# Graph convolution in two passes: relations and products by three slots, one TensorE count per six aggregates

### Which function is being tuned?

```python
# layer 0
msg = t1[src] + feat[src] * feat[dst] @ W2
msg = msg / scale[:, None]
agg = jax.ops.segment_sum(msg, dst, num_segments=n)
...
# layer 1
h_src = h_hc[src]
r_uv = r_hc[edge_type]
m = clifford_linear(h_src * r_uv, msg_w, msg_b)
m = m * gate[:, :, None]
m = m * norm[:, None, None]
h_agg = jax.ops.segment_sum(m, dst, num_segments=num_nodes)
h_out = clifford_linear(h_hc + h_agg, upd_w, upd_b)
```

### Which lines change?

Counts: of the aggregates only each sixth, and the last of a pass, counts up `s_mm`; those who wait on it wait for the sixth that covers what they need. The ring runs on over blocks (slot n in tile n mod 18). `sel` has three thirds instead of two halves. First pass: TensorE does seven aggregates, then the seven moves of the group before; VectorE writes the seven `to_s` and signals, then the seven `to_q` and signals on `s_tq`; ScalarE copies the places out one group later. Second pass: PSUM is one tensor, and relations use two sets of three banks; three slots' relations have one signal, one VectorE instruction multiplies the three slots (3 x 257 elements), and its one signal releases three aggregates. Relations are two triples ahead. `tmp` and `gprod` move into `both`, to make room for the third of `sel`.

```diff
@@ -32,12 +32,16 @@
 PER = E // NP
 GROUPS = PER // GRAN
 RG = 18
+
+MM = 6
+MMS = -(-SLOTS // MM)
 SG = 7
 SPB = C // SG
 RB = 3
 RANKS = -(-NB // RB)
+TRIPLES = -(-SLOTS // 3)
 RK = 4
 RP = R // RK
 HT = H // P
@@ -136,9 +140,9 @@
         work = sb("work", [P, 11604])
         srci = sb("srci", [P, SLOTS], I32)
         dstf = sb("dstf", [P, SLOTS])
-        both = sb("both", [P, 4 * 2 * D])
+        both = sb("both", [P, 12 * D])
         typ = sb("typ", [P, SLOTS], F16)
-        sel = both[:, 0:2 * SG * P].rearrange("p (h j e) -> p h j e", h=2, e=P)
+        sel = both[:, 0:3 * SG * P].rearrange("p (h j e) -> p h j e", h=3, e=P)
         zst = both[:, 0:4 * D].rearrange("p (r d) -> p r d", r=2)
         zts = both[:, 4 * D:8 * D].rearrange("p (r d) -> p r d", r=2)
         acc = accf[:, :].rearrange("p (b w) -> p b w", w=W)
@@ -240,7 +244,7 @@
         relb = sb("relb", [P, 3, RK, DW + 1], BF16)
         tid = sb("tid", [P, RK])
         gw = sb("gw", [P, D])
-        gprod = sb("gprod", [P, 2, D])
+        gprod = both[:, 10 * D:12 * D].rearrange("p (r d) -> p r d", r=2)
         gb = sb("gb", [P, 1])
         glog = sb("glog", [P, RK])
@@ -257,7 +261,7 @@
         mbs = sb("mbs", [P, D])
         ubs = sb("ubs", [P, D])
         pidx = sb("pidx", [P, 1])
-        tmp = sb("tmp", [P, 2, D])
+        tmp = both[:, 8 * D:10 * D].rearrange("p (r d) -> p r d", r=2)
         st = sb("st", [P, NB, 6])
         mean = sb("mean", [P, NB])
         rstd = sb("rstd", [P, NB])
@@ -311,11 +315,10 @@
         thr = sb("thr", [P, 1])
         need = sb("need", [P, 1])
-        psE = ctx.enter_context(nc.psum_tensor("psE", [P, 4, 512], F32))
-        psT = ctx.enter_context(nc.psum_tensor("psT", [P, 2, 512], F32))
-        psY = ctx.enter_context(nc.psum_tensor("psY", [P, 2, 512], F32))
-
-        psR = [psT[:, 0, :], psT[:, 1, :], psY[:, 0, :], psY[:, 1, :]]
+        ps = ctx.enter_context(nc.psum_tensor("ps", [P, 8, 512], F32))
+        psE, psT, psY = ps[:, 0:4, :], ps[:, 4:6, :], ps[:, 6:8, :]
+
+        psR = [ps[:, 2:5, :], ps[:, 5:8, :]]
         s_const = sem("s_const")
         s_pool = sem("s_pool")
@@ -433,11 +437,18 @@
         block = ctx.enter_context(nc.Block())
-        def loads(layer, b, k):
-
-            r = k % RG
-            per = 2 if r + RG < C else 1
-            return (layer * NB + b) * per + k // RG + 1
+        def loads(layer, n):
+
+            r = n % RG
+            return layer * -(-(SLOTS - r) // RG) + n // RG + 1
+
+        def summed(n):
+
+            return n // SLOTS * MMS + -(-(n % SLOTS) // MM)
+
+        def slots_of(q):
+
+            return 3 * q, min(3, SLOTS - 3 * q)
         def blocks_of(r):
             return min(RB, NB - RB * r)
@@ -556,16 +567,11 @@
                                pattern=[[-1, P]], channel_multiplier=1).then_inc(s_const, 1)
             def gathers(layer, table):
-                for b in range(NB):
-                    for k in range(C):
-                        if k >= RG:
-                            pool.wait_ge(s_mm, layer * SLOTS + C * b + k - RG + 1)
-                        elif b > 0:
-                            last = k + RG if k + RG < C else k
-                            pool.wait_ge(s_mm, layer * SLOTS + C * (b - 1) + last + 1)
-                        n = C * b + k
-                        pool.indirect_dma_start(gath[:, k % RG, :], None, table, bass.IndirectOffsetOnAxis(
-                            ap=srci[:, n:n + 1], axis=0)).then_inc(s_g[k % RG], 16)
+                for n in range(SLOTS):
+                    if n >= RG:
+                        pool.wait_ge(s_mm, summed(layer * SLOTS + n - RG + 1))
+                    pool.indirect_dma_start(gath[:, n % RG, :], None, table, bass.IndirectOffsetOnAxis(
+                        ap=srci[:, n:n + 1], axis=0)).then_inc(s_g[n % RG], 16)
             any_drop = pool.alloc_register("any_drop_pool")
@@ -665,33 +671,37 @@
             def relations(q):
-                b, k = q // C, q % C
-                if q >= 4:
-                    pe.wait_ge(s_po, q - 3)
-                n = SPB * b + k // SG
-                if k % SG == 0:
-                    pe.wait_ge(s_oht, n + 1)
-                mine = [(c, at + k % SG - first) for c, first, size, at in visits(n) if first <= k % SG < first + size]
-                for c, at in mine:
-                    for part in range(3):
-                        ins = nc.tensor.matmul(psR[q % 4][:, 0:DW], oht[0:RP, n % 2, at, :], relb[0:RP, part, c, 0:DW],
-                                               start=((c, part) == (mine[0][0], 0)),
-                                               stop=((c, part) == (mine[-1][0], 2)))
+                n0, many = slots_of(q)
+                if q >= 2:
+                    pe.wait_ge(s_po, q - 1)
+                for n in range(n0, n0 + many):
+                    g, i = n // SG, n % SG
+                    pe.wait_ge(s_oht, g + 1)
+                    mine = [(c, at + i - first) for c, first, size, at in visits(g) if first <= i < first + size]
+                    rows = psR[q % 2][:, n - n0, 0:DW]
+                    for c, at in mine:
+                        for part in range(3):
+                            ins = nc.tensor.matmul(rows, oht[0:RP, g % 2, at, :], relb[0:RP, part, c, 0:DW],
+                                                   start=((c, part) == (mine[0][0], 0)),
+                                                   stop=((c, part) == (mine[-1][0], 2)))
                 ins.then_inc(s_rel, 1)
-            def aggregate(layer, b, k):
-
+            def aggregate(layer, n):
+
+                b, k = n // C, n % C
                 if k == 0 and b >= 2:
                     pe.wait_ge(s_ev, layer * NB + b - 1)
                 if k % SG == 0:
-                    pe.wait_ge(s_sel, (layer * NB + b) * SPB + k // SG + 1)
+                    pe.wait_ge(s_sel, (layer * SLOTS + n) // SG + 1)
                 if layer == 0:
-                    pe.wait_ge(s_g[k % RG], 16 * loads(0, b, k))
-                else:
-                    pe.wait_ge(s_po, C * b + k + 1)
-                half = ((layer * NB + b) * SPB + k // SG) % 2
-                nc.tensor.matmul(psE[:, b % 2, 0:DW], sel[:, half, k % SG, :], gath[:, k % RG, 0:DW],
-                                 start=(k == 0), stop=(k == C - 1)).then_inc(s_mm, 1)
+                    pe.wait_ge(s_g[n % RG], 16 * loads(0, n))
+                elif n % 3 == 0:
+                    pe.wait_ge(s_po, n // 3 + 1)
+                third = (layer * SLOTS + n) // SG % 3
+                ins = nc.tensor.matmul(psE[:, b % 2, 0:DW], sel[:, third, k % SG, :], gath[:, n % RG, 0:DW],
+                                       start=(k == 0), stop=(k == C - 1))
+                if n % MM == MM - 1 or n == SLOTS - 1:
+                    ins.then_inc(s_mm, 1)
             def rank(r):
@@ -705,6 +715,7 @@
                 n = SPB * b + k // SG
                 if k % SG == 0:
+                    pe.wait_ge(s_tq, n + 1)
                     pe.wait_ge(s_t3, n + 1)
                 if k == 0 and b >= 2:
                     pe.wait_ge(s_so, b - 1)
@@ -716,20 +727,26 @@
             def first_pass():
                 rank(0)
-                for b in range(NB):
-                    for k in range(C):
-                        if b % RB == RB - 1 and b + 1 < NB and k == 2 * SG:
+                for n in range(NB * SPB + 1):
+                    b, g = n // SPB, n % SPB
+                    if n < NB * SPB:
+                        if b % RB == RB - 1 and b + 1 < NB and g == 2:
                             rank(b // RB + 1)
-                        aggregate(0, b, k)
-                        move(b, k)
+                        for i in range(SG):
+                            aggregate(0, SG * n + i)
+                    if n > 0:
+                        for k in range(SG):
+                            move((n - 1) // SPB, SG * ((n - 1) % SPB) + k)
             def second_pass():
-                for q in range(4):
+                for q in range(2):
                     relations(q)
-                for q in range(SLOTS):
-                    aggregate(1, q // C, q % C)
-                    if q + 4 < SLOTS:
-                        relations(q + 4)
+                for q in range(TRIPLES):
+                    n0, many = slots_of(q)
+                    for n in range(n0, n0 + many):
+                        aggregate(1, n)
+                    if q + 2 < TRIPLES:
+                        relations(q + 2)
             any_drop = pe.alloc_register("any_drop_pe")
@@ -951,6 +968,7 @@
                     ins.then_inc(s_t3, 1)
                     if g == 1 and b > 0:
                         block_out(0, b - 1)
+                    if g == 2 and b > 0:
                         places_out(b - 1)
                 block_out(0, NB - 1)
                 places_out(NB - 1)
@@ -1195,28 +1213,30 @@
             def pick_edges(layer, b, g):
                 n = (layer * NB + b) * SPB + g
```

(40 more changed lines are left out.)

### What does the profiler show before the change?

The page is one execution under the profiler, slowest core; times in us unless marked ns, Lnnn a source line. Parts: engine busy times, 40 slices in busy tenths (PEclk is TensorE's granted clock), DMA queues, the critical chain, the costliest instruction groups (busy, mean ns, idle before and its releaser), DMA issues.

```text
span 6006.9 us, 65876 instructions
## 1 busy us (share of the span) xinstructions
PE 3923.1 (65%) x19468; PEld 2748.7 (46%) x19468; DVE 2891.6 (48%) x11022; ACT 1386.8 (23%) x5769; POOL 3376.8 (56%) x3530
## 2 busy tenths in 40 slices
PE   6555555555555555558567777777777777778539
PEld 6433333333333333336345555555555555556438
DVE  8844344444444444437944444444444444445921
ACT  0044444444444444444100000000000000001202
POOL 0166666666666666661066666666666666664131
PEclk9777777777777777778878888888888888888769
DMA  4233333333333333330044444444444444443120
GB/s 94 67 92 92 95 93 93 93 94 93 93 93 93 93 93 93 93 94 25 15 132 114 115 114 115 115 113 114 115 115 114 115 115 112 115 115 93 59 75 18
DMA packets 263407, 567.79 MB, mean 95 GB/s; under 512 B 84810, under 2 KB 150439, under 8 KB 263086
## 3 DMA queue, kind: packets, MB, share of 16 engines
q0 software_dynamic: 168224, 466.63, 30.7%
q1 hardware_dynamic: 89438, 95.24, 5.1%
q10 hardware_dynamic: 5424, 2.10, 0.2%
HBM read 533.61 MB, written 30.12 MB: 94 GB/s over the span
## 4 chain that ended last, share of the span: by engine, by line
PE 47%; DVE 17%; another core or an unknown queue 14%; issue 12%; ACT 8%; DVEq 1%; DMA 1%; POOL 0%; POOLq 0%; SPq 0%; ACTq 0%
PE psE L693 26%; ACT work L949 8%; PE psT L677 7%; PE psY L677 7%; DVE both L1202 4%; DVE work L1272 2%; DVE work L1273 2%; DVE work L1145 1%; DVE work L1219 1%; PE psY L711 1%; PE psE L873 1%; PE psY L880 1%; PE psY L652 1%; PE psY L764 1%
## 5 line engine op out<-in xcount | busy, mean ns | idle before, releaser
L567 POOL DMA_INDIRECT work<-t_d,srci x3430 | 3269.8, 953 | 2232.3 <-issue 789.2
L693 PE MATMUL psE<-work,both 128*128 128x257 f32 x6860 | 2588.8, 489 | 702.3 <-issue 349.1
L693 PEld LDWEIGHTS psE<-work,both 128*128 128x128 f32 x6860 | 1297.9, 235 | 1186.1 <-issue 723.5
L949 ACT ACTIVATE work<-work 128x35 f16<-128x35 bf16 x5145 | 1163.9, 311 | 1303.8 <-DVE work L1273 867.5
L1202 DVE TENSOR_SCALAR both<-iof,dstf 128x128 f32<-128x128 f32 x3430 | 734.5, 303 | 1398.3 <-remote 762.3
L711 PE MATMUL psY<-work 128*128 128x105 f16 x1715 | 423.7, 247 | 1024.4 <-ACT work L949 595.4
L711 PEld LDWEIGHTS psY<-work 128*128 128x128 f16 x1715 | 204.3, 119 | 1209.9 <-ACT work L949 649.3
L1219 DVE TENSOR_TENSOR work<-work,psT 128x257 f32<-128x257 f32 x858 | 350.8, 420 | 665.7 <-PE psY L677 217.0
L1219 DVE TENSOR_TENSOR work<-work,psY 128x257 f32<-128x257 f32 x857 | 350.8, 421 | 652.4 <-PE psY L677 237.2
L932 ACT COPY accf<-psE 128x257 f32<-128x257 f32 x98 | 35.8, 366 | 2521.4 <-PE psE L693 2055.6
L677 PE MATMUL psT<-relb,work 125*128 125x257 bf16 x3381 | 580.3, 298 | 21.5 <-DVE work L1210 21.5
(11 more groups left out here) (251 smaller groups left out, 1989.1 us busy)
## 6 DMA issues: line engine op xcount, KB each, us to landing
work<-t_d,srci POOLq DMA_INDIRECT x3430
work<-types_d SPq DMA_DIRECT2D x245, 218.8 KB
t_d<-accf SPq DMA_DIRECT2D x14, 910.0 KB, 6.2
h_d<-accf SPq DMA_DIRECT2D x1, 6370.0 KB, 20.9
X<-in_x SPq DMA_DIRECT2D x1, 6144.0 KB
out<-X SPq DMA_DIRECT2D x6, 896.0 KB
work<-in_L_ffn_w SPq DMA_DIRECT2D x2, 1024.0 KB, 6.2
dstf<-in_dst SPq DMA_DIRECT2D x49, 17.5 KB, 1.7
```

Of the source, the lines that this page charges most:

```text
L567: pool.indirect_dma_start(gath[:, k % RG, :], None, table, bass.IndirectOffsetOnAxis(ap=srci[:, n:n + 1], axis=0)).then_inc(s_g[k % RG], 16)
L693: nc.tensor.matmul(psE[:, b % 2, 0:DW], sel[:, half, k % SG, :], gath[:, k % RG, 0:DW], start=(k == 0), stop=(k == C - 1)).then_inc(s_mm, 1)
L949: ins = nc.scalar.activation(to_s3[:, n % 2, i, j, :], to_s[:, n % 2, i, :], ACT.Copy, scale=load3[:, b // RB % 2, j, w:w + 1])
```

### How long did it take before?

| what | value |
|---|---|
| median of three runs | 6014.18 us |
| the profiled execution, its time | 6008.64 us |
| its span | 6006.9 us |
| mean granted TensorE clock | 0.819 |
| TensorE matmul busy | 3923.1 us (65%) |
| VectorE busy | 2891.6 us (48%) |
| GpSimd busy | 3376.8 us (56%) |
| ScalarE busy | 1386.8 us (23%) |
| DMA, mean over the span | 95 GB/s |

### What happened to the run time?

The edit cost 0.83% of the run time.

| | before | after |
|---|---|---|
| median time | 6008.26 us (8 runs) | 6059.58 us (8 runs) |
| ratio, 95% interval | | 1.0083 (1.0071 to 1.0095) |
| span of the profiled execution | 6006.9 us | 6044.2 us |
| granted TensorE clock | 0.819 | 0.797 |

The account below looks back on a forecast made before the run. It took the passes as bound by gather issue (1.25 us) plus full-ring waits for TensorE's count. Passes falling from 4956 to 4288 us give 5346 us; 100 us for coarser release makes 5446 us, between 5340 and 5700 us.

Parts of the forecast that it names:

- The forecast gain: Both passes: 4956 us falls to 4288 us at 1.25 us per gather, 668 us less.
- the floor of both passes: GpSimd's gather issue when it waits for nothing: 0.95 us plus a gap of 0.30 us, so 1.25 us.
- a backlog of TensorE's own counts: TensorE signals, one per slot in the first pass and two in the second, falling to about 0.31 and 0.5.
- Coarser release: Ring tiles free up to five aggregates late, products wait for three gathers: 0.03 us per slot, 100 us in all.
- The triples: Second pass: VectorE's products, 0.42 us for one slot before, get shorter, but off the path.
- The strongest way to the other side: Gather latency fills the ring; 18 tiles shrink to about 15.5, passes 5755 us, kernel 6813 us; slower by over 0.2%: 0.07.

### Why was the prediction wrong?

The kernel became slower because only each sixth aggregate (the matmul that sums a slot) counts up: with a count at every aggregate alone put back it took 6014.76 us, against 6059.58 us with the whole change and 6008.98 us for the kernel before. The forecast gain did not come, because fewer counts did not make them earlier and the gathers did not come faster.

**What bounds the passes (missed).** The prediction took 1.25 us, the time from one gather to the next when GpSimd waits for nothing, as the floor of both passes, and the 0.19 us above it as waits that the change would remove. The measured pace stayed at about 1.44 us per gather when the changed kernel had a count at every aggregate again (1042 gathers in 1500 us of the first pass, 1045 with a count by six), when its ring had 12 tiles instead of 18 as well (1041), and in the kernel before when each gather fetched half the bytes (1042 gathers, 6006.67 us against 6009.54 us). With half the rows GpSimd's instruction fell to 0.91 us and the pauses grew in its place, with the ratio of the times at 1.0007. With six tiny memsets behind each gather, which stretch the issue from 1.25 to 1.38 us, the kernel took 88 us more instead of 432 us. This is where the 668 us of the forecast went: the 0.19 us were not waits that a quicker count removes. The 1.44 us are no sharp floor either: one memset added 21 us of issue and 18 us arrived, two added 38 us and 28 us arrived, and with six the pace rose to 1.48 and 1.50 us. Whether fewer gathers would be faster was not tried. In the changed kernel the pauses behind bursts of 6, 12 and 18 gathers (1.26, 2.2 to 2.3 and 3.23 us, apart from nine of 2.50 us behind 6) grow with the burst: what is not paid while issuing is paid in the pause.

**Why TensorE's counts come late (missed).** The prediction saw VectorE start 9.9 us after the matmul that it waited for and read a backlog of TensorE's own counts, one or two per slot. That is the step that failed. With 0.31 counts per slot instead of 1.14 the counts of the first pass came as late as before (median of the moves' counts 5.7 us, 5.0 us before), and with a count at every aggregate put back into the changed kernel, 2858 more in all, it became faster. The lateness goes with the gathers and not with the number of counts. In the first pass of the changed kernel all issued gathers had written their last packet in only 7% of the time, and 61% of the recorded changes that came over 1 us late fell there (in the kernel before, 21% in 4%). So GpSimd waits for counts of which many come only when its own gathers have run out.

**Coarser release (right mechanism, wrong size and stage).** The prediction set aside 0.03 us per slot in both passes, 100 us in all, against a gain that did not exist. In the first pass the release by six cost nothing (2462.6 us from the first gather to the last, 2465.7 us before). In the second it cost 40 us: 2533.7 us with it, 2494.0 us with a count at every aggregate, 2491.1 us before the change. This is the main cause of the measured outcome. One pause of the second pass after the change shows how it costs:

```profile
3515.41 0.95 POOL L573 DMA_INDIRECT work<-t_d,srci  x1 [0.30 <-issue]
3519.74 0.68 DVE L1228 TENSOR_SCALAR work<-work,tid 125x512 bf16<-125x512 f16 x2 [14.67 <-remote]
...
3521.71 1.82 DVE L1239 TENSOR_TENSOR work<-work,ps 128x771 f32<-128x771 f32 x2
3522.72 2.94 PE L701 MATMUL ps<-work,both 128*128 128x257 f32 x6 [13.39 <-DVE work L1239]
...
3525.94 0.94 POOL L573 DMA_INDIRECT work<-t_d,srci  x1 [9.57 <-PE ps L701]
```

The ring is full when the held signals arrive at 3519.74 us. VectorE must then make one-hots, `sel` and a product, and TensorE three aggregates (six matmul instructions), before the last of the six counts. GpSimd starts 6.2 us after VectorE. With single counts a tile comes free after each aggregate, and in the second pass of the changed kernel with single counts the longest wait of GpSimd put down to TensorE was 3.4 us instead of 9.6 us. In the changed kernel 102 us of pauses of the second pass came within 1 us of the aggregate whose count was needed (2 us before the change), where the pauses with an aggregate long over fell from 329 to 273 us: together +44 us, as the second pass shows (+43 us).

**The triples (right).** The prediction called VectorE's shorter products (one instruction for three slots) off the path. With a count at every aggregate the triples leave the kernel at 1.0009 of before. Beside the count by six they help: products and relations by one slot and counts by six took 6083.26 us.

**The strongest way to the other side (right direction, wrong reason).** The prediction's main rival said that releasing by six shrinks the usable ring from 18 to 15.5 tiles and gives 6813 us. A ring of twelve tiles with single counts took 6007.76 us, so the number of tiles does not matter here between 12 and 18; the granularity of their release does, and it cost 0.8%, not 13%.

**What stays open.** What it is in a gather that takes 1.44 us, and why it holds TensorE's counts, is not settled. Each gather of half the rows, and each of half the bytes, left 16 data packets and 16 packets of 4 bytes in the trace, a full one 32 and 16. The 16 small ones are a part that no run changed; the other is most of GpSimd's instruction (0.91 us with half the rows, 0.95 us with all). The small ones go with the gather's semaphore: of one gather the last was over at 1505.95 us, and the last recorded count came at 1506.09 us. The Trainium skill, "DMA: Bandwidth & Descriptors", section "Why a DMA increments its semaphore by 16 and not by 1", says that on GpSimd's path all 16 engines post their increment whatever the shape; the trace agrees, with 16 per gather of 128 and of 64 rows. That these 16 increments are the cause is not shown; no run with fewer gathers was made.

### What carries over to other kernels?

When several engines show idle time and one of them issues small indirect DMAs, count the DMAs per microsecond in stages that are built differently. If the pace is the same everywhere (1.44 and 1.45 us here), suspect a price per DMA, and judge a change by whether it lowers their number, not by the waits that it seems to remove. Fewer semaphore counts were no gain by themselves here, and the coarser count cost where its last member stood at the end of a chain through other engines (40 us in the second pass, none in the first).

### What did the runs show of the hardware that was not expected?

- Signals of TensorE are held while gathers run. I measured the time from the end of a signalling instruction to the next recorded change of its semaphore. For the moves, which count once per seven, the median in the first pass was 5.0 us before the change and 5.7 us after it (220 of 238 and 236 of 237 changes are on record). In the stretches without gathers (2750 to 3000 us and 5580 to 6000 us) the median of all TensorE's signals was 0.01 us in both kernels. In the first pass ScalarE's median was 0.9 us before and 4.0 us after the change, and VectorE's was 0.01 us in both. The gathers themselves did not slow down: the one issued at 1503.51 us had its last recorded count at 1506.09 us, 2.6 us later, after 17 others without a pause.
- The time of GpSimd's instruction is not that of the gather: it lasted 0.95 us, and the data packets of the one issued at 1503.51 us began at 1505.13 us. The Trainium skill, "Perfetto Trace Analysis", section "DMA Instruction — SWDGE (GPSIMD)", says that the profiler's end of such an instruction is the end of descriptor generation and not of the movement; the trace agrees.
- Small GpSimd work behind a gather is nearly free at first: one memset of 0.12 us stretched the issue by 0.006 us and two by 0.011 us, since they lie in the 0.30 us that the engine idles before each gather. Six stretched it by 0.126 us.
